# Ternary weights of a fused attention and feed-forward block: six slots for the sum over the down weights, a reread in 0.5 MB rows clipped on GpSimd and VectorE, and a first down projection that follows the rows

**Trace summary.** One profiled execution on the slowest core, in us unless ns is written; L12 is line 12 of the kernel. 1 busy time (PEld: TensorE's weight loads), 2 busy tenths in 40 slices (PEclk: granted clock), 3 DMA queues, 4 the chain that ended last, 5 costly groups with the idle time before them and its releaser, 6 DMA issues.

```text
span 3471.5 us, 54594 instructions; the slowest of 8 cores (3460.8 to 3471.5 us)
## 1 busy us (share of the span) xinstructions
PE 3169.3 (91%) x16878; PEld 1486.5 (43%) x16878; DVE 2370.2 (68%) x4511; ACT 1386.5 (40%) x1857; POOL 31.2 (1%) x36
## 2 busy tenths in 40 slices
PE   2035699999999999999999999999999999999998
PEld 0012344444444444444444444444444444444443
DVE  1645666777667776776677676776677677776674
ACT  3854433343333333343334333343334333333332
POOL 0011000000000000000000000000000000000000
PEclk7567899999999999999999999999999999999999
DMA  9566444344333443344434443343334443434332
GB/s 302 181 202 192 121 87 96 78 95 94 92 86 84 93 91 88 83 96 89 97 75 92 90 92 86 85 93 90 89 82 95 91 97 82 88 92 92 86 79 71
DMA packets 756576, 355.11 MB, mean 102 GB/s; under 512 B 719683, under 2 KB 719812, under 8 KB 754116
## 3 DMA queue, kind: packets, MB, share of 16 engines
q1 hardware_dynamic: 747588, 318.06, 39.1%
q0 software_dynamic: 8704, 33.56, 2.9%
HBM read 142.81 MB, written 33.55 MB: 51 GB/s over the span
## 4 chain that ended last, share of the span: by engine, by line
PE 85%; DMA 7%; DVE 2%; issue 2%; ACT 2%; SPq 2%; DVEq 0%; ACTq 0%; POOLq 0%
PE pF L429 25%; PE pF L439 25%; PE pF L493 22%; PE pS L415 6%; PE pF L501 3%; DMA small<-wdT 3%; PE pS L456 2%; DMA expT<-exp 2%; DMA wide<-wuT 1%; PE pF L472 1%; SPq L312 1%; ACT wide L594 1%; SPq L320 0%; PE pF L392 0%; ACT small L604 0%
## 5 line engine op out<-in xcount | busy, mean ns | idle before, releaser
L429 PE MATMUL pF<-wg,xqT 128*128 128x512 fp8e4 x4096 | 976.8, 382 | 98.9 <-DVE wu L712 58.8
L493 PE MATMUL pF<-wd,hqT 128*128 128x512 fp8e4 x4096 | 979.1, 380 | 37.4 <-DVE wd L721 31.3
L439 PE MATMUL pF<-wu,xqT 128*128 128x512 fp8e4 x4096 | 970.5, 380 | 0.4 <-DVE h_sb L816 0.4
L640 ACT ACTIVATE gsb<-pF,xst 128x512 f32<-128x512 f32 x512 | 351.7, 687 | 837.7 <-PE pF L429 834.2
L429 PEld LDWEIGHTS pF<-wg,xqT 128*128 128x128 bf16 x4096 | 402.2, 98 | 589.7 <-issue 112.6
L816 DVE SCALAR_TENSOR_TENSOR h_sb<-pF,xst,gsb 128x512 f32<-128x512 f32 x512 | 382.7, 747 | 298.5 <-ACT gsb L640 182.4
L439 PEld LDWEIGHTS pF<-wu,xqT 128*128 128x128 bf16 x4096 | 390.9, 98 | 427.0 <-issue 5.2
L493 PEld LDWEIGHTS pF<-wd,hqT 128*128 128x128 bf16 x4096 | 358.9, 98 | 357.1 <-issue 41.5
L575 ACT ACTIVATE exp<-pS,nmax 128x384 bf16<-128x384 f32 (+1 forms) x512 | 278.6, 573 | 262.4 <-DVE nmax L864 164.6
L822 DVE TENSOR_REDUCE hst<-h_sb 128x1 f32<-128x512 f32 x512 | 345.8, 675 | 0.0
L864 DVE TENSOR_REDUCE nmax<-pS 128x1 f32<-128x384 f32 (+1 forms) x512 | 281.3, 550 | 54.1 <-DVE pS L856 0.2
(11 more groups left out here) (96 smaller groups left out, 1883.1 us busy)
## 6 DMA issues: line engine op xcount, KB each, us to landing
xb<-x SPq DMA_DIRECT2D x64, 512.0 KB, 3.9
small<-wdT POOLq DMA_DIRECT2D x32, 1024.0 KB, 6.3
xr<-x SPq DMA_DIRECT2D x64, 512.0 KB, 3.8
y<-xr SPq DMA_DIRECT2D x64, 512.0 KB, 3.4
wide<-wuT SPq DMA_DIRECT2D x7, 2048.0 KB, 17.0
wide<-wgT SPq DMA_DIRECT2D x4, 2048.0 KB, 36.8
expT<-exp SPq DMA_TRANSPOSE x512, 2.3
wide<-wqkvT SPq DMA_DIRECT2D x2, 2048.0 KB, 14.3
```

Of the source, the lines that this page charges most:

```text
L429: mm = e.matmul(out=bank(2 * n + 2), lhsT=xqT[t % 2][:, k * 128:(k + 1) * 128], rhs=wg_sb[:, k, n * 512:(n + 1) * 512], start=(k == 0), st ...
L439: mm = e.matmul(out=bank(2 * n + 3), lhsT=xqT[t % 2][:, k * 128:(k + 1) * 128], rhs=wu_sb[:, k, n * 512:(n + 1) * 512], start=(k == 0), st ...
L493: e.matmul(out=bank(nb), lhsT=hqT[:, k * 128:(k + 1) * 128], rhs=wd_sb[:, k, nb * 512:(nb + 1) * 512], start=(k == 0), stop=False)
L640: e.activation(out=g_sb[n % 2][:], in_=bank(2 * n + 2), func=AF.Silu, scale=xst[t % 3][:, 25:26]).then_inc(Ss, 1)
```

**Old kernel.**

| what | value |
|---|---|
| median of 3 runs | 3476.0 us (3475.95 to 3478.9) |
| profiled execution, own time | 3473.29 us |
| its span, slowest core (all cores) | 3471.5 us (3460.8 to 3471.5) |
| TensorE busy | 3169.3 us, 91% of the span |
| VectorE busy | 2370.2 us, 68% |
| ScalarE busy | 1386.5 us, 40% |
| GpSimd busy | 31.2 us, 1% |
| first gate projection of tile 0 starts | 218.22 us |
| first gate projection of tile 2 starts | 398.69 us |

**Computes.**

```python
def _weight_quant(w):
    scale = 1.0 / jnp.clip(jnp.mean(jnp.abs(w)), 1e-05)
    wq = jnp.clip(jnp.round(w * scale), -1.0, 1.0) / scale
    return w + jax.lax.stop_gradient(wq - w)
...
def _act_quant(x):
    scale = 127.0 / jnp.clip(jnp.max(jnp.abs(x), axis=-1, keepdims=True), 1e-05)
    xq = jnp.clip(jnp.round(x * scale), -128.0, 127.0) / scale
    return x + jax.lax.stop_gradient(xq - x)
def _bitlinear(x, w):
    return jnp.einsum('bsi,oi->bso', _act_quant(x), _weight_quant(w))
...
def _L0_attn_ref(x, ln_g, ln_b, w_qkv, w_out):
    # layer norm; qk, v = (xn @ w_qkv.T) split in two; 8 heads of 64; windows of 128 tokens,
    # each looking at its neighbour windows; rotary with a length scale; softmax; @ w_out.T
...
def _L0_ffn_ref(x, w_gate, w_up, w_down):
    gate = jax.nn.silu(_bitlinear(x, w_gate))
    up = _bitlinear(x, w_up)
    return _bitlinear(gate * up, w_down)
x = L0_attn_x                                # (16, 4096, 1024) float32
xn = _layernorm(x, axis=-1)
x = x + _L0_attn_ref(xn, ...) + _L0_ffn_ref(xn, ...)   # w_gate, w_up (4096, 1024), w_down (1024, 4096)
```

**Modification.** The down weights' first pass goes through six 1 MB slots in place of two (the two of before and four in the memory of the final down weights). Three of its sixteen parts are summed on VectorE and thirteen on ScalarE, and its order is such that the eight row blocks that come last stay where they are. The second pass rereads the other 24 row blocks one by one, 0.5 MB each, through eight places and one place ahead; ScalarE scales a row block, GpSimd makes the first clip pass (subtract and min), VectorE the second (max, into fp8). GpSimd also issues the row loads, between its clips. The down projection of tile 0 goes row block by row block, both column halves of one after another, each as soon as its row block is clipped; the other tiles' order is as before. Scaling and clipping of the row blocks is spread over tile 1's eight column blocks (two each) and the eight heads' softmax that follows. The sum over the down weights is read after the next tile's query, key and value projection in place of before it.

The up weights change as well: u0 is loaded once, not twice, one half block of the gate sum and one and a half blocks of the up sum go from ScalarE to VectorE, and three of the eight up blocks are quantised in halves. Gate of tile 0 starts after five whole up blocks, up after the first halves of the last three, and its columns 2048 and on after the second halves. Buffers are laid out anew so that the memory that the slots use is free until the last row block is clipped, and the queries' rotation of tiles 0 and 1 is moved to later points on VectorE. Left out of the cut below: the buffers, the order of the gate and up loads and sums, the splitting of the up pieces, and the waits for the moved rotation.

```diff
--- before.py
+++ after.py
...
+        pieces = tuple(("g", c, 0, DI) for c in (0, 1, 4, 5, 6, 7, 3, 2))
+        pieces += tuple(("u", c, 0, DI) for c in (0, 5, 3, 4, 6))
+        pieces += tuple(("u", c, 0, 2048) for c in (1, 2, 7)) + tuple(("u", c, 2048, DI) for c in (1, 2, 7))
+        N_GATE, N_HALF, N_ALL = 8, 16, 19
...
+        down_f32 = wd_sb[:].rearrange("p b n -> p (b n)").bitcast(F32)
+        part_slots = [s[:] for s in small] + [down_f32[:, i * 2048:(i + 1) * 2048] for i in range(4)]
+        row_slots = [s[:, h * 1024:(h + 1) * 1024] for s in part_slots for h in range(2)]
+        parts = tuple(range(4, 16)) + tuple(range(4))
+        part_slot = (0, 1, 2, 3, 4, 5, 0, 1, 2, 3, 4, 5, 0, 1, 4, 5)
+        on_vector = (4, 7, 10)
...
+        def part_summed(p):
+            if p in on_vector:
+                return Vsd, on_vector.index(p) + 1
+            return Ssd, p + 1 - sum(v < p for v in on_vector)
+        def part_landed(p):
+            return LdP[part_slot[p]], 16 * (1 + sum(q == part_slot[p] for q in part_slot[:p]))
+        row_loads = {8: (7, part_summed(9))}
+        row_loads.update({9 + i: (i, (Vwd, i + 1)) for i in range(4)})
+        row_loads.update({13 + i: (8 + i, (Vwd, i + 5)) for i in range(4)})
+        row_loads.update({17 + i: (i, (Vwd, i + 10)) for i in range(4)})
+        row_loads.update({21: (10, (Vwd, 16)), 22: (11, (Vwd, 17))})
+        row_loads.update({23 + i: (i, (Vwd, i + 18)) for i in range(4)})
+        row_loads[27] = (11, (Vwd, 23))
+        row_loads.update({28 + i: (i, (Vwd, i + 24)) for i in range(4)})
+        row_place = {k: row_slots[(0, 1, 2, 3, 8, 9, 10, 11)[k]] for k in range(8)}
+        row_landed = {}
+        for k in range(8, 32):
+            slot = row_loads[k][0]
+            row_place[k] = row_slots[slot]
+            row_landed[k] = (LdK[slot], 16 * (1 + sum(row_loads[j][0] == slot for j in range(8, k))))
...
-            e.wait_ge(Vwq, 9)
...
-                    e.wait_ge(Ssd, c - 1)
-                load_part(c)
-            for c in range(16):
-                if c < 2:
-                    e.wait_ge(Ssd, c + 15)
+            for p in range(16):
+                if p < 2:
+                    e.wait_ge(Vwq, N_GATE + 2)
+                elif p < 6:
+                    e.wait_ge(Vwq, N_GATE + 2 + p // 2)
                 else:
-                    e.wait_ge(Vwd, c - 1)
-                load_part(c)
+                    before = max(q for q in range(p) if part_slot[q] == part_slot[p])
+                    e.wait_ge(*part_summed(before))
+                src = wdT[parts[p] * 256:(parts[p] + 1) * 256, :].rearrange("(b p) n -> p b n", p=128)
+                e.dma_start(out=part_slots[part_slot[p]].rearrange("p (b n) -> p b n", n=D),
+                            in_=src).then_inc(LdP[part_slot[p]], 16)
+            def load_row(k):
+                slot, emptied = row_loads[k]
+                e.wait_ge(*emptied)
+                e.dma_start(out=row_slots[slot], in_=wdT[rows(k), :]).then_inc(LdK[slot], 16)
+            load_row(8)
+            for k in range(32):
+                e.wait_ge(Ssc, N_ALL + k + 1)
+                e.tensor_scalar(out=row_place[k], in0=row_place[k], scalar1=MAGIC, scalar2=1.0,
+                                op0=OP.subtract, op1=OP.min).then_inc(Pwd, 1)
+                for j in range(9, 32):
+                    if row_loads[j][1][1] == k:
+                        load_row(j)
...
                 mm.then_inc(Tg, 1)
             def up(t, n):
+                if t == 0 and n % 4 == 0:
...
             def down(t, lo, hi):
                 for m in range(lo, hi):
-                    nb, k = m // 32, m % 32
-                    if m == 16:
+                    k, nb = (m // 2, m % 2) if t == 0 else (m % 32, m // 32)
+                    if t == 0 and nb == 0:
+                        e.wait_ge(Vwd, k + 1)
+                    if k == 16 and nb == 0:
                         e.wait_ge(LdH[1], 16 * (t + 1))
-                    if m == 0 and t == 0:
-                        e.wait_ge(Vwd, 16)
-                    if m == 0:
+                    if k == 0 and nb == 0:
                         e.wait_ge(LdH[0], 16 * (t + 1))
                         if t + 1 < NT:
...
                         if s >= 4:
                             values(tp, s - 4)
-                if t == 0:
-                    e.wait_ge(Ssd, 16)
-                    total(2, 16)
                 if t + 1 < NT:
                     project(t + 1, 0)
                     project(t + 1, 1)
+                if t == 0:
+                    e.wait_ge(Ssd, 13)
+                    e.wait_ge(Vsd, 3)
...
+                e.activation(out=place[name][:, lo:hi], in_=place[name][:, lo:hi], func=AF.Identity,
+                             bias=magic[:], scale=wmean[:, 4 + i:5 + i]).then_inc(Ssc, 1)
...
+            def add_part(p):
+                data = part_slots[part_slot[p]]
+                e.wait_ge(*part_landed(p))
+                if p < 12:
+                    junk = data
+                else:
+                    junk = wd_sb[:, 0:2, :].rearrange("p b n -> p (b n)")
+                    e.wait_ge(Ssd, part_summed(p)[1] - 1)
+                e.activation(out=junk, in_=data, func=AF.Abs, saturate=False,
+                             accum_out=wsums[:, 32 + p:33 + p]).then_inc(Ssd, 1)
+            def scale_row(k):
+                if k >= 8:
+                    e.wait_ge(*row_landed[k])
+                e.activation(out=row_place[k], in_=row_place[k], func=AF.Identity,
                              bias=magic[:], scale=wmean[:, 6:7]).then_inc(Ssc, 1)
...
+            scale_piece(9)
             swap_halves(0)
-            for c in range(6, 8):
-                add_chunk(1, c)
-            e.wait_ge(Vbc, 4)
-            for k in range(3):
-                scale_chunk(1, k)
-            e.wait_ge(Vwq, 11)
-            for k in range(3, 8):
-                add_part(k - 3)
-                scale_chunk(1, k)
+            for j in range(10, 16):
+                scale_piece(j)
+            add_part(0)
+            add_part(1)
+            for j in range(16, 19):
+                scale_piece(j)
             for t in range(NT + 1):
...
                         if t == 1:
                             if n == 0:
                                 e.wait_ge(Vbc, 6)
-                            scale_part(2 * n)
-                            scale_part(2 * n + 1)
-                if tp == 0:
-                    e.wait_ge(Vwd, 16)
+                            scale_row(2 * n)
+                            scale_row(2 * n + 1)
                 if tp >= 0:
                     for h in range(NH):
                         soften(tp, h)
+                        if t == 1:
+                            scale_row(16 + 2 * h)
+                            scale_row(17 + 2 * h)
                 if t + 2 < NT:
...
+            def clip_row(k):
+                e.wait_ge(Pwd, k + 1)
+                if k:
+                    e.wait_ge(Vwd, k)
+                e.tensor_scalar(out=wd_sb[:, k, :], in0=row_place[k], scalar1=-1.0, scalar2=None,
                                 op0=OP.max, saturate=False).then_inc(Vwd, 1)
...
+                    if t == 0 and n in (2, 4, 6):
+                        add_part(on_vector[n // 2 - 1])
                     if t == 1:
-                        clip_part(2 * n)
-                        clip_part(2 * n + 1)
+                        clip_row(2 * n)
+                        clip_row(2 * n + 1)
                 if tp >= 0:
                     for h in range(3, NH):
                         row_max(tp, h)
-                if t < NT:
+                        if t == 1:
+                            clip_row(10 + 2 * h)
+                            clip_row(11 + 2 * h)
+                if t == 1:
+                    chunk_max(1, 7)
+                    h_scale(1)
+                    down_scales(1)
+                    quantise_h(1, 0)
+                    quantise_h(1, 1)
+                    for k in range(26, 32):
+                        clip_row(k)
+                    e.wait_ge(Vwd, 32)
+                elif t < NT:
                     chunk_max(t, 7)
-                    if t == 0:
-                        mean(2)
-                    if t == 1:
-                        e.wait_ge(Vwd, 16)
                     h_scale(t)
+                    if t:
+                        down_scales(t)
                     quantise_h(t, 0)
                 if tp >= 0:
                     weigh(tp, 0)
-                if t < NT:
...
```

More of the change, by code:

```diff
@@ L145, in build_nc @@
         xr = [sb(f"xr{i}", [128, D], F32) for i in range(2)]
-        exp_sb = [sb(f"exp{i}", [128, 384], BF16) for i in range(4)]
-        expT = [sb(f"expT{i}", [128, 384], BF16) for i in range(4)]
+        qrot_odd = [sb(f"qrot1_{c}", [128, 1024], BF16) for c in range(3)]
         attn_tm = sb("attntm", [128, 512], BF16)
         attnT = sb("attnT", [128, 512], BF16)
```

(131 more changed lines are left out.)

65 lines of the change are left out of this document (25 added, 40 removed).

**Forecast.** The prediction took TensorE to bound the steady tiles, but not the start, where GpSimd would pace the second pass. Down sum at 235, plus 80 and 10, put tile 2 near 327 us, 72 sooner: 3405 us, range 3380 to 3440.

**Outcome.** The edit cost 0.75% of the run time.

The changed kernel takes 3502.9 us (median of four runs, 3501.84 to 3506.89) against 3477.2 us before (the three runs above and one more): 1.0075 times the time, 95% interval 1.006 to 1.009. It is slower by 25.7 us. Every run time from here on is the median of executions in which both dies had the same granted clock.

A forecast was written before the change was run, and what follows sets the result against it.

The forecast's parts named there:

- the down sum: First pass over the down weights: six slots load at about 260 GB/s, sum complete at about 235 us, 37 us sooner.
- a second pass: Reread of the down weights: 32 row blocks at about 2.5 us, 80 us in place of 105, last row at about 317.
- the pacer: Second pass: GpSimd sets the pace, clip 0.6 to 2.5 us plus load issue 0.71, together about 2.5 us per row block.
- a tail: From the last row block to tile 2's start: about 10 us remain of 22, so tile 2 starts near 327 us.
- the price of one GpSimd instruction: Second pass: GpSimd's clip of one row block, taken as 0.6 to 2.5 us from VectorE's 1.23 us for two.
- the strongest way to be slower: Second pass: GpSimd's clip, held up by VectorE, over 5.5 us per row block with issue; time 3497 us; slower had chance 0.04.
- Gate of tile 0: Up path: gate begins after five of eight up blocks, near 192 us, some 25 us before 218.22.
- the steady tiles behind: Everything after tile 2's gate start repeats unchanged, bound by TensorE, so the start's gain or loss appears whole in the time.

The follow-up runs named there:

- its control: The kernel before with the DMA transposes of the activations replaced by plain copies of the same size, nothing else changed: 3451.6 us, ratio 0.9940.

**Why the prediction was wrong.**

The forecast was 3405 us, 72 us faster, from three gains in the start: the down sum 37 us sooner, a second pass at 2.5 us for a row block in place of 3.3 (80 us in place of 105), with GpSimd as the pacer, and a tail of 10 us in place of 22 behind the last row block. Tile 2 was to start at 327 us in place of 398.7. Measured was 3502.9 us, 25.7 us slower.

**The main cause: GpSimd's clip pass over a 128x1024 float32 row block takes 3.61 us at the least and 3.87 us in the mean, and it sets the pace of the second pass.** With the issue of the next load behind most of them (0.6 to 1.5 us) a row block takes 4.4 us: 142 us for 32, against 90.5 us before, when VectorE made both passes. Tile 2 starts only behind the last. With the clip moved to VectorE and all else of the change kept, the kernel took 3404.4 us against 3470.2 with it on GpSimd; with half the columns on GpSimd 3423.5; and the kernel before with only this pass moved to GpSimd went from 3451.6 to 3518.5 us (all of these with the DMA transposes of the activations replaced by plain copies).

**The step that failed is the price of one GpSimd instruction.** No row of the kernel before showed GpSimd at arithmetic. The forecast bounded it by VectorE's pass (1.23 us for two row blocks, so 0.6) and about four times that (2.5), and took 2.5 us with the issue, so some 1.8 for the clip. The clip alone is 5.2 times VectorE's 0.69 us for the same shape, outside the bound. It named GpSimd as the pacer and as the strongest way to be slower, but put that case at 5.5 us for a row block, and gave "slower" a chance of 0.04. By its own sum (tile 2 at 398.7 before, sum at 235, tail 10) the break-even was 4.8 us, so the measured 4.4 alone would have left some 12 of the 72 us; with the first clip and the tail where they fell the break-even was 3.5 us ((398.7 - 14.7 - 270.5) / 32). By that sum it took the clip's price and the smaller misses below together to turn the sign. Thirty-two instructions in a row on the path that sets the end make every error of one microsecond in their price 32 us.

The Trainium skill, page GPSIMD Engine Reference, section 4.1 Engine selection, advises VectorE for elementwise work, puts GpSimd at about half its speed for two inputs and says that one-input work runs "roughly line-rate". This case agrees with the advice and not with the last figure: a one-input pass of two operations ran at 3.5 ns for each element of a partition, against VectorE's 0.67.

**The down sum: the direction held, the size did not.** It was to come at 235 us and was read at 257.9 on the profiled core (243.7 to 250.3 on the others). Six slots did load faster: 274 GB/s in the mean from 177 to 230 us, against 190 and 210 with two slots, in the stretches from 200 to 250 and from 250 to 300 us of the kernel before. But the last two loads wait, in GpSimd's order, for a sum that VectorE makes after its seventh column block. GpSimd's issues of the down loads:

```profile
211.21 1.43 POOL L407 DMA_DIRECT2D wd<-wdT  x2 [6.02 <-DVE wsums L785]
219.89 0.71 POOL L407 DMA_DIRECT2D small<-wdT  x1 [7.26 <-issue]
230.31 0.71 POOL L407 DMA_DIRECT2D small<-wdT  x1 [9.71 <-issue]
247.59 1.43 POOL L407 DMA_DIRECT2D wd<-wdT  x2 [16.56 <-DVE wsums L785]
```

GpSimd sat for 16.56 us with two slots' loads unissued. That sum moved to ScalarE brought the down sum 12.6 us forward and the time 8.7 us down (3461.5 us against 3470.2, both with the transposes replaced).

**The rest of the sum.** Gate of tile 0 came at 186.8 us, better than the 192 forecast. The forecast had the row blocks begin with the sum; the first clip begins 12.6 us behind it (257.91 to 270.51), since ScalarE runs tile 1's first gate activation ahead of the first scaling. The kernel before shows the same lag (sum read at 272.08 us, first clip at 285.95), and the 3.3 us that the forecast took for a row block before had it inside; from clip to clip it was 2.8. The tail after GpSimd's last clip is 14.7 us (412.7 to 427.4), where it was 22 after VectorE's last clip before; about 10 was forecast. So: 257.9 + 12.6 + 142.2 + 14.7 = 427.4 us for tile 2, 28.7 later than before on the cores that the two profiles show. The forecast's own terms, 235 + 80 + 10, make 325 us (it said 327). Of the 102 us between, the pace makes 62, the late sum 23, the first clip's lag 13 and the tail 5. That the steady tiles behind would repeat unchanged held: 3071.9 us from there to the end, 3072.8 before.

The rest of the change does gain. With VectorE making both passes a row block took 2.3 us, a little less than the forecast's 2.5, and the kernel was 47.2 us faster than its control, not 72. That its 3404.4 us lies beside the forecast 3405 is chance: replacing the transposes had by itself brought the kernel before to 0.9940 of its time.

**A smaller part that is not fully settled.** On the median core the changed kernel lost about 18 us (3485 against 3467 in the two profiled executions); the rest comes of a few cores that end late, others in each execution. In the profiled one it is core 4, whose loads of the first pass into the memory of the final down weights took 11.9 us to land in the median against 8.6 to 10.0 on the other cores (170 to 245 us), and one of whose transposes took 22.8 us against 7.7 to 9.8. With the transposes replaced by plain copies the cores of the changed kernel all end between 3460 and 3471 us in the eight executions that its median is of, and the loss is 18.6 us. That the transposes and the fuller queues of the first pass get in each other's way would fit these numbers; it is not shown, and the cause of the seven microseconds stays open.

**What to carry to other kernels.**

An idle engine is not a free one: before a pass is handed to GpSimd, its price for that shape has to be known from a row, and where none exists the range must be wide enough that the verdict can turn. A serial step that is repeated 32 times on the path multiplies every error in its price; work out the break-even price first and ask how sure one is to be below it. When one engine both computes and issues loads in order, a late input to one item also holds back the loads behind it.

**What the runs showed of the hardware.**

GpSimd's two-operation tensor_scalar on float32 is near linear in the elements of a partition: at the least 1.92 us for 512, 3.61 for 1024, 7.08 for 2048, about 3.4 ns for each element and 0.2 us besides.

GpSimd's and VectorE's passes in SBUF stretch each other: VectorE's clip of a row block has a median of 1.14 us beside GpSimd's work and 0.69 without it, GpSimd's goes from 3.61 up to 4.79 us, and beside GpSimd clips of 7.09 us VectorE's 0.81 us normalisation took 8.00 us once, and a pass over 128x2 elements, 0.21 us before, took 6.96. The Trainium skill, page SBUF — State Buffer, section Who interferes with whom, tells of a port pair that GpSimd shares with VectorE's 2-port modes as an exclusive lock, so that the one that comes second fully blocks. The 8.00 us agree with a full block; which of the two came first they do not show (VectorE's row begins 0.36 us ahead of GpSimd's).
